# A branch hint on the back edge of the loops of two gather phases in a graph network kernel

## The diff under test

Every loop of the two gather phases gets `hint_back_edge=True`. [...] Bodies, blocks, semaphores and waits stay as they are. The four second loops of phase 1 are hinted through a new helper without `head_slot`.

```diff
         def aligned(engine, begin, end):
-            return nc.Fori(begin, end, engines=bass.OrderedEngineSet([engine.engine]),
+            return nc.Fori(begin, end, engines=bass.OrderedEngineSet([engine.engine]), hint_back_edge=True,
                            head_slot={engine.engine: 0})
+
+        def hinted(engine, begin, end):
+            return nc.Fori(begin, end, engines=bass.OrderedEngineSet([engine.engine]), hint_back_edge=True)
...
-            with sp.Fori(HI, pairs - 1) as i:
+            with hinted(sp, HI, pairs - 1) as i:
...
-            with pe.Fori(HI, pairs) as i:
+            with hinted(pe, HI, pairs) as i:
...
-            with act.Fori(HI, pairs) as i:
+            with hinted(act, HI, pairs) as i:
...
-            with dve.Fori(HI, pairs) as i:
+            with hinted(dve, HI, pairs) as i:
```

## What the kernel has to compute

```python
edge_index = jnp.stack([src, dst])
x = _layernorm(x + _L0_gnn_ref(x, ..., src, dst), axis=-1)
x = _layernorm(x + _L1_gnn_ref(x, edge_attr_4, node_vec, ..., edge_index), axis=-1)
x = _layernorm(x + _L2_gnn_ref(x, edge_index, ...), axis=-1)
x = _layernorm(x + _L3_gnn_ref(edge_index, edge_type_9, x, ...), axis=-1)
# phase 0, in _L0_gnn_ref
score = jnp.exp(jnp.clip(jnp.sum(k[src] * q[dst], axis=-1) / SCALE, -5.0, 5.0))
wv = jax.ops.segment_sum(v[src] * score[..., None], dst, num_segments=n)
# phase 1, in _L1_gnn_ref
h = jnp.concatenate([xi, xj, ea], axis=-1) @ Wpre + bpre
s1 = jax.ops.segment_sum(h, dst, num_segments=n_nodes)
s2 = jax.ops.segment_sum(h * h, dst, num_segments=n_nodes)
mn = jax.ops.segment_min(h, dst, num_segments=n_nodes)
mx = jax.ops.segment_max(h, dst, num_segments=n_nodes)
```

## Baseline

| what | value |
|---|---|
| median of three executions | 3455.18 us |
| profiled execution, time | 3462.8 us |
| profiled execution, span | 3461.1 us |
| instructions in the profile | 29072 |
| POOL busy | 1808.5 us (52%) |
| VectorE (DVE) busy | 2111.6 us (61%) |
| TensorE (PE) busy | 1466.7 us (42%) |
| ScalarE (ACT) busy | 1224.9 us (35%) |
| mean granted TensorE clock | 0.617 of full speed |
| row gathers of phase 0 | 815, mean 1007 ns busy |
| row gathers of phase 1 | 815, mean 1002 ns busy |
| chain that ended last, largest shares | issue 24%, DVE 23%, PE 18%, ACT 13% |

### One profiled run, no edit

The page is one execution under the profiler, slowest core; times in us unless marked ns, Lnnn a source line. Parts: engine busy times, 40 slices in busy tenths (PEclk is TensorE's granted clock), DMA queues, the critical chain, the costliest instruction groups (busy, mean ns, idle before and its releaser), DMA issues.

```text
span 3461.1 us, 29072 instructions
## 1 busy us (share of the span) xinstructions
PE 1466.7 (42%) x4593; PEld 635.6 (18%) x4594; DVE 2111.6 (61%) x3680; ACT 1224.9 (35%) x3195; POOL 1808.5 (52%) x1818
## 2 busy tenths in 40 slices
PE   3034445445434343344233344442333222449995
PEld 2001111111111110113011111110011000437552
DVE  5745567677655565566466777785566657543464
ACT  0022234333323233440345555564454445201121
POOL 3366666666666666640666666566666664020001
PEclk9995566657555556665555555555555555659995
DMA  5222222222221222210111121121111111017310
GB/s 125 70 47 48 49 50 51 51 49 52 50 52 46 51 52 52 51 41 14 37 49 49 49 59 49 50 60 39 49 47 49 37 24 20 2 68 240 114 61 6
DMA packets 124347, 186.67 MB, mean 54 GB/s; under 512 B 62045, under 2 KB 79154, under 8 KB 124127
## 3 DMA queue, kind: packets, MB, share of 16 engines
q0 software_dynamic: 57776, 89.59, 12.3%
q1 hardware_dynamic: 48894, 70.70, 6.5%
q10 hardware_dynamic: 17618, 25.71, 2.0%
HBM read 146.04 MB, written 39.84 MB: 54 GB/s over the span
## 4 chain that ended last, share of the span: by engine, by line
issue 24%; DVE 23%; PE 18%; ACT 13%; DVEq 12%; another core or an unknown queue 6%; ACTq 1%; POOL 1%; DMA 1%; SPq 0%; POOLq 0%
ACT arena L1163 8%; PE mm L687 4%; DVE arena L1697 4%; PE mm L821 4%; DVE red L1711 3%; PE l L741 2%; DVE red L1814 2%; PE hist L763 2%; DVEq L1593 2%; DVEq L1710 2%; DVE score L1677 2%; PE hist L873 2%; PE l L943 1%; PE l L873 1%
## 5 line engine op out<-in xcount | busy, mean ns | idle before, releaser
L549 POOL DMA_INDIRECT arena<-b_tab,lin x815 | 816.7, 1002 | 579.2 <-issue 260.8
L549 POOL DMA_INDIRECT arena<-kv_tab,rec x815 | 820.7, 1007 | 375.1 <-issue 330.9
L741 PE MATMUL l<-arena,identB 128*128 128x512 bf16 x996 | 398.6, 564 | 624.6 <-DVE arena L1697 446.4
L1163 ACT ACTIVATE arena<-arena,lin 128x64 f32<-128x64 f32 x1984 | 505.8, 335 | 221.2 <-issue 221.2
L821 PE MATMUL mm<-Wslots,eaT 48*128 48x512 f32 x248 | 234.1, 1097 | 697.1 <-ACT eaT L1157 385.0
L1814 DVE TENSOR_REDUCE red<-arena 128x128 f32<-128x2048 f32 x189 | 459.3, 2486 | 14.0 <-issue 13.1
L1697 DVE TENSOR_SCALAR arena<-arena,digit 128x512 bf16<-128x512 int16 x744 | 258.0, 417 | 161.1 <-remote 81.7
L741 PEld LDWEIGHTS l<-arena,identB 128*128 128x128 bf16 x996 | 114.9, 127 | 896.9 <-DVE arena L1697 513.3
L763 PE MATMUL hist<-arena,oh_lo 125*128 125x225 bf16 x400 | 170.6, 583 | 168.9 <-DVE arena L1668 130.9
L821 PEld LDWEIGHTS mm<-Wslots,eaT 48*128 48x128 f32 x248 | 72.1, 320 | 788.0 <-ACT eaT L1157 398.2
L1160 ACT ACTIVATE arena<-arena 128x1024 f32<-128x1024 f32 x62 | 65.5, 1057 | 388.9 <-DVE arena L1837 248.2
(11 more groups left out here) (384 smaller groups left out, 2439.6 us busy)
## 6 DMA issues: line engine op xcount, KB each, us to landing
arena<-at_tab SPq DMA_DIRECT2D x50, 800.0 KB, 4.5
at_tab<-T ACTq DMA_DIRECT2D x25, 800.0 KB
arena<-kv_tab,rec POOLq DMA_INDIRECT x815
arena<-b_tab,lin POOLq DMA_INDIRECT x815
at_pack<-arena SPq DMA_DIRECT2D x25, 256.0 KB
T<-at_pack SPq DMA_DIRECT2D x25, 256.0 KB
lin_tab<-lin ACTq DMA_DIRECT2D x62, 64.0 KB
lin<-lin_tab SPq DMA_DIRECT2D x62, 56.0 KB
```

Source lines behind the costliest of these rows:

```text
L549: return pool.indirect_dma_start(dst, None, table, offs(ap=index, axis=0))
L741: last = pe.matmul(l3[:, 0, :], identB[:], hot[:, j], start=False, stop=True, skip_group_check=True)
L1163: last = act.activation(dst[:, s], hh[u][:, s, 0:C], ACT.Identity, bias=bias[:, s:s + 1])
```

## Measured

Run time stayed within half a per cent, up by 0.49%.

The changed kernel took 3476.49 us (median of 14 runs, 3464.88 to 3486.8), the kernel before 3457.85 us (median of 14 runs, 3438.69 to 3476.1) beside it. The ratio is 1.0049, 95% interval 1.003 to 1.0068: slower by about 17 us, where 3400 us and a gain had been forecast.

What follows compares the result with a forecast made beforehand. The prediction took POOL's row gathers to pace both gather phases. From 3455 us it subtracted 65 us gained from stalls and added 12 us for markers, about 3400 us, range 3200 to 3520 us.

Steps and rivals of the forecast that it cites:

- I count only about an eighth of the 520 us as gained: 65 us: Both gather phases: 62 iterations lose about 520 us in stalls; the hints were to win back about an eighth, 65 us.
- The marking instruction costs 62 x 0.2 = 12 us: Gather loops: one marker per iteration, estimated below one POOL gap of 0.30 us, adds 0.2 us each, 12 us in all.
- Both phases are paced by POOL's row gathers, and each iteration loses about 8.5 us: Both gather phases: POOL's gathers set the pace; about 80 us in 400 are lost, about 8.5 us per iteration.
- slower by over 0.3%: 0.32: Whole kernel: the outcome that the change makes it slower by over 0.3%, given a chance of 0.32.

## Review

### Why the prediction was wrong

**"I count only about an eighth of the 520 us as gained: 65 us"**: this is the step that failed. No run shows the 65 us. That the engines stood waiting for instructions, and that a hint would shorten this, was the author's reading and was not shown. What the runs showed in its place: from 250 to 1280 us, deep in phase 0, and from 1650 to 2740 us in phase 1 the queues carried no instruction packet, before the change or after it, and both kernels show 23 and 36 instruction packets over the whole span. In the loops VectorE executes at most 143 instructions per iteration, ScalarE at most 95, POOL at most 84 and TensorE at most 136 with its matmuls. The hints changed only the few packets near the first turn of a loop; four such packets of 8192 bytes went to other places, and no gain from it is seen in the times. Idle time that ended by "remote" or "issue" had been read as a fetch, though neither word names one.

**The main cause of the loss is that one more instruction stands at the head of every loop iteration, hint or not; by which way it costs is not shown.** With a plain instruction in the place of each of the 278 hints the kernel took 1.0056 times the time of before (1.0032 to 1.008), and the changed kernel on the same chip 1.0054 (1.0031 to 1.0077). Four such instructions at each head in phase 0 alone made 1.0105 (1.0079 to 1.013), 0.26% for each, and hints in phase 0 alone 1.002 (1.0 to 1.0041). The 1.0105 rests on 6 executions, the others on 10 or more. Code that stands a slot later cannot be told apart from it by the plain instructions, but four plain instructions on VectorE in phase 1, which move all of VectorE's later code, made 0.9993 (0.9975 to 1.0011). One result does not fit a price paid evenly at every head: with all 278 hints kept and only VectorE's marker of phase 1 moved from the head into the body the ratio was 1.0011 (0.9995 to 1.0026), on a chip on which the changed kernel was not timed.

**"The marking instruction costs 62 x 0.2 = 12 us"**: near in size, the whole loss being about 17 us, though what one marker costs on which engine is not shown. It had been set off against a gain of 65 us that was not there.

**"Both phases are paced by POOL's row gathers, and each iteration loses about 8.5 us"**: the loss is real and is not touched. From 450 to 3000 us POOL waited 847.7 us before and 849.9 us after within the phases, some 450 us of it in the normal gaps of 0.30 us between gathers. In many of the stalls the sequencers issue one instruction per 1.40 us; how much of the loss that makes up was not added up, and its cause stays open. Nor do the gathers alone set the pace: four instructions more on VectorE alone, in phase 0, made the kernel 1.005 times as long (1.0028 to 1.0073).

**"slower by over 0.3%: 0.32"**: this is what came, at a ratio of 1.0049. The number of instruction packets did not rise (23 and 36 in both kernels), and the loss is 17 us / 62 = 0.27 us per iteration. The single terms worked out from the instruction records, 0.02 us on VectorE, 0.05 on TensorE, 0.08 on ScalarE and on POOL, sum to 0.23 us in phase 0. That all of them lie on the path one behind another is argued, not shown. Of four plain instructions per head in phase 0, those on VectorE alone made 1.005 and those on all four engines 1.0105, on two chips: VectorE's share is about half, if both chips price it alike.

**Where an extra instruction was free**: on VectorE in phase 1 the hint took a median of 1.39 us, 26.8 us in sum, and looked like the culprit. Yet one plain instruction there made 0.9994 (0.998 to 1.0007), and four made 0.9993. So these instructions looked dear and cost nothing: with four of them the wait ahead of a step's first operation rose by 103.5 us, the next wait fell by 72.7 us, and the time stayed. That holds for the plain instructions; moving the marker away from there, as said, gave 1.0011.

**What stays open**: where phase 1's share is paid (hints everywhere but on VectorE's phase 1 made 1.003, with VectorE's marker moved into the body 1.0011, overlapping intervals on one chip). Nor do the profiles place the 17 us. From entry to last back edge TensorE's loops of phase 0 took 1365.4 us before and 1362.7 and 1354.8 us in two profiles of the changed kernel; behind the loops of phase 1, where no hint stands, it was 524 us before and 535 and 543 us after, with a granted clock of 0.63 before and 0.60 after in the first 120 us. With four plain instructions per head in phase 0 the loops of phase 0 did grow, to 1383.0 us. Kernels with one and four plain instructions on VectorE's phase 1, which took no more time than the kernel before on their chip, were as long behind the loops (537 and 539 us). So it is open whether the loss of the single instruction is paid in the loops or behind them.

### What to carry to other kernels

Before hinting a loop, ask the trace whether it fetches: the rows of the instruction queues over a window inside the loop answer that, and where there are none a hint is one more instruction per iteration, which here, on all loops, went with 0.5% more time. An unexplained stall that ends on several engines at once is no evidence of a fetch: here ScalarE and VectorE went on within 0.01 us of each other, with no instruction packet from 250 to 1280 us. To find out whether something acts or merely occupies a slot, put a plain instruction in its place, then four. And time the changed kernel on the same chip as each variant: here the ratios of two chips could not be joined.

### What the runs showed of the hardware that was not expected

- The sequencers of VectorE and POOL fell to one instruction per 1.40 us, on VectorE for 3 to 11 us at a time. ScalarE's 0.35 us activations stood 1.40 us apart in the rows shown. In the kernel before, 239 idle times of at most 1.1 us ahead of those activations sum to 221.2 us.
- In the two places shown these stretches stand beside long runs of gathers and ended 3.9 us and 2.4 us after the last gather (the second: VectorE at 2401.80 us after a gather that ended at 2399.39 us in the changed kernel):

```profile
2398.45 0.94 POOL L552 DMA_INDIRECT arena<-b_tab,lin  x1 [0.30 <-issue]
...
2401.80 1.23 DVE L1832 TENSOR_TENSOR arena<-arena,lin 128x1024 f32<-128x1024 f32 x1 [10.72 <-issue]
```

- Where they fell moved with small changes. In phase 0 the loop heads of VectorE were slow (over 0.5 us above their median) once in 31 in the kernel before and with one plain instruction in VectorE's phase 1, but 8 times in the changed one, and also 8 times with four plain instructions in phase 1 alone, a kernel that took no more time.
- With hints the packet of instructions near the first turn of a loop was moved at another time or not there: four such packets in every kernel without hints, none in the two profiles with all of them.
- A marker took 0.03 to 0.04 us itself and 0.07 to 0.08 us to the next instruction at the fast pace (medians on VectorE, ScalarE and POOL in phase 0), but the median of VectorE's loop heads rose by only 0.02 us.
